# One masking multiply over four heads in place of two over two heads each

## What was changed

One VectorE instruction per step multiplies the mask onto PT of all four heads, where there were two instructions on two heads each. It waits for both of the step's exponentials, and it counts `pm_ready` up once per step; TensorE waits for that one count.

```diff
-            ("st_full", 64), ("p_ready", 64), ("pm_ready", 64), ("p_used", 32), ("u_ready", 4),
+            ("st_full", 64), ("p_ready", 64), ("pm_ready", 32), ("p_used", 32), ("u_ready", 4),
...
-                    for pr in range(2):
-                        dve.wait_ge(*at("p_ready", b, 2 * n + pr + 1))
-                        if pr == 0 and n % (2 * NT) >= 2:
-                            dve.wait_ge(*at("p_used", b, n - 1))
-                        nc.vector.tensor_tensor(
-                            PM[:, n % 2, 2 * pr:2 * pr + 2, :], PT[:, n % 3, 2 * pr:2 * pr + 2, :],
-                            M1[:, t:t + 1, hs(it)].to_broadcast([P, 2, HALF]), ALU.mult).then_inc(sems["pm_ready"], 1)
+                    dve.wait_ge(*at("p_ready", b, 2 * n + 2))
+                    if n % (2 * NT) >= 2:
+                        dve.wait_ge(*at("p_used", b, n - 1))
+                    nc.vector.tensor_tensor(PM[:, n % 2, :, :], PT[:, n % 3, :, :],
+                                            M1[:, t:t + 1, hs(it)].to_broadcast([P, 4, HALF]), ALU.mult).then_inc(sems["pm_ready"], 1)
...
-                pe.wait_ge(*at("pm_ready", b, 2 * n + 2))
+                pe.wait_ge(*at("pm_ready", b, n + 1))
```

## The computation

```python
scores = jnp.einsum('bhid,bhjd->bhij', q, k) / np.sqrt(dh)
attn = jax.nn.softmax(scores, axis=-1)
for r in range(Wv.shape[0]):
    v_r = (src @ Wv[r] + bv[r]).reshape(Bb, Nn, h, dh).transpose(0, 2, 1, 3)
    mask = (adj_matrix == r)[:, None]
    out = out + jnp.einsum('bhij,bhjd->bhid', attn * mask, v_r)
```

## Baseline

| what | value |
|---|---|
| median of 3 runs | 2308.57 us |
| span of the profiled execution | 2312.2 us |
| TensorE matmul (PE) busy | 1978.8 us (86%) |
| VectorE (DVE) busy | 1752.0 us (76%) |
| ScalarE (ACT) busy | 1110.2 us (48%) |
| GpSimd (POOL) busy | 413.7 us (18%) |
| L1030, mask multiply on DVE | 602.9 us in 512 instructions, idle 209.3 us before them |
| L746, exponentials on ACT | 496.2 us in 512 instructions, idle 292.1 us before them |
| L1301, products with PM on PE | 276.0 us in 2048 matmuls, idle 45.7 us before them |
| L1301, products with PT on PE | 278.5 us in 2048 matmuls |

### One profiled run, no edit

The page is one execution under the profiler, slowest core; times in us unless marked ns, Lnnn a source line. Parts: engine busy times, 40 slices in busy tenths (PEclk is TensorE's granted clock), DMA queues, the critical chain, the costliest instruction groups (busy, mean ns, idle before and its releaser), DMA issues.

```text
span 2312.2 us, 28449 instructions
## 1 busy us (share of the span) xinstructions
PE 1978.8 (86%) x9176; PEld 779.3 (34%) x9176; DVE 1752.0 (76%) x2088; ACT 1110.2 (48%) x1521; POOL 413.7 (18%) x159
## 2 busy tenths in 40 slices
PE   3676888898988988988898888989898998988997
PEld 1333322253224432244232542225322442243233
DVE  6575987888876778867878788777887778778761
ACT  2343446543653445635455345544465454633552
POOL 0002700064001610035100550006400130012000
PEclk8788879997998979989799888999899997988887
DMA  3115302141022300232020420213102210231000
GB/s 117 37 46 98 112 1 37 31 107 47 1 37 66 100 21 1 37 92 84 10 37 5 107 74 1 37 43 96 46 2 37 47 46 10 37 55 46 1 1 9
DMA packets 37756, 105.29 MB, mean 46 GB/s; under 512 B 5904, under 2 KB 6288, under 8 KB 37456
## 3 DMA queue, kind: packets, MB, share of 16 engines
q1 hardware_dynamic: 37584, 103.12, 18.4%
HBM read 73.35 MB, written 4.19 MB: 34 GB/s over the span
## 4 chain that ended last, share of the span: by engine, by line
issue 54%; PE 19%; POOL 11%; DVE 7%; DMA 6%; ACT 2%; POOLq 0%; DVEq 0%; SPq 0%; ACTq 0%
POOL NM L522 7%; PE pv L1301 6%; DMA AN<-in_adjT 6%; PE st L1293 4%; POOL M L515 3%; DVE MX L1005 3%; PE ms L1229 2%; PE st L1264 1%; DVE PM L1030 1%; DVE LP L879 1%; DVE LP L888 1%; PE ms L1165 1%; POOL PT L489 1%; PE ms L1209 1%; PE ms L1116 1%
## 5 line engine op out<-in xcount | busy, mean ns | idle before, releaser
L1030 DVE TENSOR_TENSOR PM<-PT,M 128x1024 f32<-128x1024 f32 x512 | 602.9, 1221 | 209.3 <-ACT PT L746 208.1
L1005 DVE TENSOR_REDUCE MX<-st 128x1 f32<-128x1024 f32 x512 | 609.0, 1219 | 159.8 <-PE st L1264 157.9
L746 ACT ACTIVATE PT<-st 128x1024 f32<-128x1024 f32 x512 | 496.2, 1020 | 292.1 <-PE st L1293 292.1
L1264 PE MATMUL st<-KS,QS 96*128 96x512 bf16 x1024 | 359.7, 455 | 127.7 <-DVE MX L1005 51.6
L489 POOL TENSOR_TENSOR PT<-PT,POW 128x8 f32<-128x8 f32 x32 | 59.0, 1844 | 1683.4 <-DVE PT L803 1683.4
L1293 PE MATMUL st<-QS,KS 99*128 99x512 bf16 x1024 | 298.2, 415 | 27.8 <-issue 20.0
L1301 PE MATMUL pv<-PM,VV 128*32 128x512 f32 x2048 | 276.0, 612 | 45.7 <-DVE PM L1030 45.7
L1229 PE MATMUL ms<-LP,WHS 128*128 128x512 f32 x512 | 251.9, 618 | 60.4 <-DVE WHS L898 59.1
L1301 PE MATMUL pv<-PT,VV 128*32 128x512 f32 x2048 | 278.5, 616 | 0.0
L654 ACT ACTIVATE LP<-LP,LMIN 128x1024 f32<-128x1024 f32 x128 | 147.0, 1149 | 181.9 <-DVE LMIN L888 181.9
L1264 PEld LDWEIGHTS st<-KS,QS 96*128 96x128 bf16 x1024 | 93.2, 108 | 374.0 <-DVE MX L1005 190.3
(11 more groups left out here) (146 smaller groups left out, 1806.9 us busy)
## 6 DMA issues: line engine op xcount, KB each, us to landing
AN<-in_adjT SPq DMA_DIRECT2D x64, 512.0 KB, 3.5
AM<-in_adjT SPq DMA_DIRECT2D x64, 512.0 KB, 3.4
QS<-QP SPq DMA_DIRECT2D x96, 128.0 KB, 5.3
KS<-QP SPq DMA_DIRECT2D x96, 128.0 KB, 5.5
XT<-in_xT SPq DMA_DIRECT2D x8, 512.0 KB, 3.6
out_T<-PM SPq DMA_DIRECT2D x8, 512.0 KB, 2.6
MAT<-in_mats SPq DMA_DIRECT2D x1, 1280.0 KB, 5.5
QS<-CR SPq DMA_DIRECT2D x48, 8.0 KB
```

What stands on the lines that cost most here:

```text
L746: nc.scalar.activation(PT[:, n % 3, 2 * pr:2 * pr + 2, :], st[pr][:, :, :], ACT.Exp).then_inc(sems["p_ready"], 1)
L1005: nc.vector.reduce_max(MX[:, g, t, h:h + 1], st[tick % 2][:, :, :].rearrange("p a n -> p (a n)"), AX.X).then_inc(sems["mx_read"], 1)
L1030: nc.vector.tensor_tensor(PM[:, n % 2, 2 * pr:2 * pr + 2, :], PT[:, n % 3, 2 * pr:2 * pr + 2, :], M1[:, t:t + 1, hs(it)].to_broadcast([P, ...
L1264: ins = nc.tensor.matmul(st[tick % 2][:, half, :], QS[0:KROWS, h, t * P:(t + 1) * P], KS[0:KROWS, h, hs(half)], start=True, stop=True)
```

## Measured

Slower: a run takes 0.84% more time than it did.

The kernel with the merged multiply takes 2331.01 us (2328.31 to 2331.11, 4 runs) against 2309.89 us (2306.96 to 2312.36): a ratio of 1.0084, 95% interval 1.0070 to 1.0098, which is 19.4 us (16.2 to 22.6) slower. Differences in time in this document are worked out from such ratios; the two medians themselves lie 21.1 us apart. The profiled execution has a span of 2326.5 us, where it was 2312.2. Its mean granted TensorE clock is 0.888 of full, where it was 0.887, so the mean clock does not account for the difference.

The account below looks back on a forecast made before the run. VectorE was taken to limit about 8 steps of each woven group, after waiting for ScalarE; TensorE runs without a gap in the last two graphs. +5 + 8.4 + 3.6 = +17 us gives 2325 us, between 2312 and 2337.

Parts of the forecast that it names:

- The saving: Each step's mask multiply: one over four heads estimated at 2.29 us, with 0.07 us of lead-in saved.
- The loop in the last two graphs: Bare steps: merged multiply ends at 2211.30, products and scores come 0.3 us later per two steps, 0.15 per step.
- 8.4 us for the steps: Last two graphs: 4 groups x 14 steps x 0.15 us longer each.
- 3.6 us for the ends of groups: Ends of the four bare groups: no scores stand between, up to 0.9 us more bare each time.
- The start of the woven groups: Fourth multiply ends 0.76 us later, woven-in chain behind it; 0.45 left in each of 12 groups, about +5 us.
- the regained part: Woven groups: about 0.3 of the 0.76 us regained before TensorE stops depending on VectorE.
- The gain that was set against it: Woven steps where VectorE is the limit: 12 groups x 8 steps x 0.07 give back 6.7 us at most.

## Review

### Why the prediction was right

**The main cause.** A group is 16 steps of the second stage; in the first six graphs other work is woven into its groups (12 of them), in the last two graphs not (4 bare groups). The merged multiply has to wait for the second exponential of its step, which the first of the two small ones did not. With both small multiplies kept and only that wait added, the kernel took 29.6 us more; with the multiply merged only in those steps where both exponentials are long there, it took 6.2 us less. So the wide instruction costs nothing by itself, and the lost overlap with ScalarE outweighs what it saves: 19.4 us slower in all. The prediction said so, and 2325 us, slower by 17; measured were 2331.01 us. Merged only in the first four steps of the woven groups the kernel was 12.0 us slower, and merged only in the bare groups 11.3 us slower; less the 6.2 us gained that adds up to 17.1 us, within the interval of 16.2 to 22.6, though each of the three is good to about 4 us only.

**The saving.** The prediction took one multiply over four heads to last 2.29 us instead of 2.36 for two. It lasts 2.290 us. The Trainium skill, "VectorE: DVE Perf Modes", section "The TRN2 errata — SBUF-src ops pay a fixed extra latency per instruction", gives (N+151)/0.96 ns for an fp32 tensor_tensor add, with 2291 ns measured for N = 2048, and 1224 ns for N = 1024 by estimate from it; this case's traces agree for the multiply, with 2290 and 1221 ns. The same section says that a large tile pays the fixed part once and small tiles pay it each time. The woven steps where VectorE is the limit go that way, 4.95 us where it was 5.02, and it is no statement on what the later start of the large tile costs. No more than 0.07 us is saved, because two small multiplies in a row took 2.36 us and not twice 1.22.

**The loop in the last two graphs.** The prediction said that each step would take 0.15 us longer, two steps 5.96 us where they took 5.65, because the 0.61 us by which the multiply used to be early is less than the 0.9 us by which it comes later; the trace after shows 5.97. The loop is scores, both exponentials, multiply, products, scores two steps on. With only every second step of the bare groups merged the four groups lost 10.3 us, against 10.5 with all merged: each round of two steps has to pass a merged multiply either way. The two terms, 8.4 us for the steps and 3.6 us for the ends of groups, make 12 where 10.5 were measured. At the ends, the time from the start of the last pair of exponentials to the copy of the sums went from 4.61 to 5.45 us, 0.84 where "up to 0.9" was said. So it was the term for the steps that came out too large: 10.5 - 4 x 0.84 = 7.1 us instead of 8.4, because not all of 14 steps of a group lie in the steady loop. In each bare group the exponentials fall behind by 0.31 us six times, once in two steps, so 12 of the 16 steps count: 4 x 6 x 0.31 = 7.4 us; the rest comes from the first four steps, which ran from 0.5 us shorter to 0.3 us longer than before.

**The start of the woven groups.** The prediction put the start of the woven-in chain 0.76 us later, of which 0.3 would be regained, leaving 0.45 in each of 12 groups, about 5 us. The first woven-in instruction came 0.86 us later in the mean, the stretch in which VectorE is the limit got 0.55 us shorter, and the groups 5.4 us longer in sum, 0.45 each. Counted by the exponentials, 0.86 - 0.55 is not what reaches the end: in the mean over the 12 groups the pair of exponentials comes 0.86 us later than before in the sixth of the 16 steps, 0.59 in the tenth and 0.45 in the twelfth, and it stays so to the end. So the path is the predicted one, but that the 0.45 was met is in part luck: the delay was 0.1 larger than said, and so was the regained part, 0.41 for 0.3, for which the prediction gave no working. With the multiply merged at the group's start alone, the groups got 1.04 us longer each: nothing else regains it.

**The gain that was set against it.** The prediction gave back "6.7 us at most", for 8 steps in each of 12 groups: merged there alone, the kernel was 6.2 us faster (2.5 to 9.9), and the groups in its trace 4.4 us shorter. VectorE's stretch got 0.55 us shorter in each group, the 8 x 0.07 of the prediction; 0.41 of it reached the end, 12 x 0.41 = 4.9 us. In the full change this gain is real too, but it is spent on the later start.

**What stays open.** The groups explain 15.9 of the 19.4 us, a little under the interval of 16.2 to 22.6; the remaining stretches of the two profiled executions differ by -1.6 us, so no trace shows a further loss. In part that is the choice of executions: the profiled one after was the fastest of its four, and the two spans are only 14.3 us apart, where the medians are 21.1. The kernel with the added wait was slower by 29.6 us while its groups show 23.6; its profiled execution, too, was the fastest of four, and its span is 21.2 us above the one before. What the slower executions spend more was not traced.

### What to carry to other kernels

Before two instructions are merged, look at what the first one starts on: if its input is ready earlier than the second one's, the merge trades a lead-in (0.07 us here) for the producer's second instruction (0.9 us here), and here it paid only in steps where the engine had a backlog and both inputs lay ready. An engine with idle time in a step can still be on the loop that sets the step: compare the time by which its result is early (0.61 us here) with the delay that the change adds. Where a kernel has both kinds of steps, a condition on the step can keep the gain without the loss (here 0.9973 of the time before, against 1.0084 for merging everywhere).

### What the runs showed of the hardware that was not expected

A merged multiply that counted its semaphore up by 2 started later than one that counted by 1, but not everywhere. Merged in the eight steps of a woven group where VectorE is the limit, in the five graphs that the kernel runs in a loop, it started 0.27 us after the start of the small instruction ahead of it (L898) with the count by 2, and 0.20 us with the count by 1. In the last two graphs it started 0.09 us after the end of the second exponential with the count by 2, and 0.03 us with the count by 1. That ate up the 0.07 us that merging saves, and the kernel was 4.6 us slower instead of 6.2 us faster. In the first graph, which has its own code ahead of the loop, the count by 2 cost nothing:

```profile
338.85 0.29 DVE L898 TENSOR_SCALAR WHS<-WH,ERCP 128x128 f32<-128x128 f32 x1
339.06 2.28 DVE L1032 TENSOR_TENSOR PM<-PT,M 128x2048 f32<-128x2048 f32 x1
...
343.99 2.28 DVE L1032 TENSOR_TENSOR PM<-PT,M 128x2048 f32<-128x2048 f32 x1
```

What differs in the loop is what VectorE's instruction queue (DVEq) runs for the wait ahead of the multiply. The first row is of the kernel with the count by 1 (two steps from 1232 us on), the other two of the kernel with the count by 2 (two steps from 1229 us on); columns: how many, their length in ns, start of the first and of the last:

```profile
L1030 DVEq FUSED_REGOPS  x2: 46/46/46, 1232.5 to 1237.5; - x2
```

```profile
L1030 DVEq FUSED_REGOPS  x2: 46/46/46, 1230.1 to 1235.2; - x2
L1030 DVEq EVENT_SEMAPHORE  x2: 21/21/21, 1230.2 to 1235.2; - x2
```

With the count by 2 a semaphore instruction stands between the register instruction and the multiply, once a step, and the multiply starts behind it, at 1230.30. In the first graph there is one too, but without a register instruction ahead of it: it starts at 338.9 and lasts 50 ns, and so has ended before the multiply starts at 339.06. So the later start goes with the extra wait instruction, where that comes last, and not with the count as such. That it is the cause was not tried in a run of its own.

The start of a group varies by about 1 us between groups of the same code. In the trace with the count by 2, the first 8 us of the second group of two successive graphs look like this (columns: stretch, its length, busy us of PE, PEld, DVE, ACT and POOL with their instructions, granted clock, DMA share, GB/s):

```profile
652.80:660.80 8.00, 7.32 (x22) 2.09 (x24) 3.55 (x4) 5.16 (x7) 0.00 (x0) 0.57 0.95 129
```

```profile
928.00:936.00 8.00, 7.01 (x28) 2.22 (x27) 3.59 (x4) 5.17 (x8) 0.00 (x0) 0.79 0.95 129
```

The granted clock was 0.57 of full in the one, mostly the lower level of 1.2 GHz, and 0.79 in the other, in part the upper level of 2.4 GHz, and the first logit came 16.98 and 16.00 us after the first exponential. In both, TensorE had been busy for only 0.64 and 0.68 us of the 3 us before. What decides it stays open. With 12 such groups it may be part of why 15 executions of the kernel before spread by 12.5 us (2304.89 to 2317.38); that was not traced.
